# Attention over an image in a fused normalise, project and attend kernel: the first and last tile of an image get other places and another order for turned chunks and split parts

**Trace summary.** The page is one execution under the profiler, slowest core; times in us unless marked ns, Lnnn a source line. Parts: engine busy times, 40 slices in busy tenths (PEclk is TensorE's granted clock), DMA queues, the critical chain, the costliest instruction groups (busy, mean ns, idle before and its releaser), DMA issues.

```text
span 2035.4 us, 31065 instructions
## 1 busy us (share of the span) xinstructions
PE 1920.5 (94%) x9656; PEld 1620.7 (80%) x9656; DVE 1198.6 (59%) x2244; ACT 896.9 (44%) x1283; POOL 898.9 (44%) x516
## 2 busy tenths in 40 slices
PE   1789989999999999999988998999999999999997
PEld 1678878888888888888766787888888888888885
DVE  8976656565656555655559666555454555555542
ACT  1654443444344444444447443344444344434442
POOL 0245524444344444444444552444445443444453
PEclk9889989999999999999989999999999999999998
DMA  6022234444545545455472232344444444444443
GB/s 235 32 72 74 66 84 124 128 111 131 130 131 124 139 98 139 113 141 131 130 254 76 83 89 51 90 108 121 126 114 127 108 119 98 120 121 120 116 117 83
DMA packets 223146, 232.74 MB, mean 114 GB/s; under 512 B 21504, under 2 KB 189696, under 8 KB 223104
## 3 DMA queue, kind: packets, MB, share of 16 engines
q1 hardware_dynamic: 223104, 232.23, 42.4%
HBM read 72.76 MB, written 25.17 MB: 48 GB/s over the span
## 4 chain that ended last, share of the span: by engine, by line
PE 86%; issue 4%; DVE 3%; POOL 2%; DMA 2%; ACT 1%; SPq 1%; POOLq 0%; DVEq 0%; ACTq 0%
PE ps L779 51%; PE ps L846 23%; PE ps L847 11%; DVE x_blk L989 1%; DMA x_img<-in_x_dram 1%; PE ps L857 1%; SPq L423 1%; POOL h_lo L267 1%; POOL pt_lo L292 1%; POOL w_lo L286 1%; DMA pt_raw<-probs 1%; SPq L362 0%; DVE max_part L1307 0%; ACT e_img L598 0%; DMA w_raw<-in_w_proj_dram 0%
## 5 line engine op out<-in xcount | busy, mean ns | idle before, releaser
L292 POOL TENSOR_TENSOR pt_lo<-pt_raw,pt_hi 128x1024 fp32r<-128x1024 f32 x256 | 619.4, 2437 | 813.2 <-ACT pt_hi L633 813.2
L846 PE MATMUL ps<-v_hl,pt_hi 128*128 128x512 f32 x2048 | 734.3, 402 | 10.7 <-POOL pt_lo L292 10.7
L1098 DVE TENSOR_SCALAR_CACHE_REDUCE probs<-ps 128x512 f32<-128x512 f32 x512 | 352.2, 691 | 542.3 <-PE ps L779 525.2
L847 PE MATMUL ps<-v_hl,pt_lo 128*128 128x256 f32 x2048 | 576.1, 281 | 0.0
L846 PEld LDWEIGHTS ps<-v_hl,pt_hi 128*128 128x128 f32 x2048 | 386.1, 189 | 103.7 <-issue 11.3
L779 PE MATMUL ps<-k_hi,q_hi 128*128 128x512 f32 x1024 | 402.5, 393 | 14.1 <-DVE probs L1098 14.1
L633 ACT CAST pt_hi<-pt_raw 128x1024 fp32r<-128x1024 f32 x256 | 267.1, 1044 | 333.7 <-DMA pt_raw<-probs 317.5
L779 PE MATMUL ps<-k_hi,q_lo 128*128 128x512 f32 x1024 | 401.3, 392 | 0.0
L779 PE MATMUL ps<-k_lo,q_hi 128*128 128x512 f32 x1024 | 400.8, 391 | 0.0
L847 PEld LDWEIGHTS ps<-v_hl,pt_lo 128*128 128x128 f32 x2048 | 388.6, 190 | 0.6
L1109 DVE STREAM_TRANSPOSE probs<-probs 128x1024 f32<-128x1024 f32 x256 | 318.9, 1246 | 116.0 <-ACT probs L626 101.9
(11 more groups left out here) (129 smaller groups left out, 2167.5 us busy)
## 6 DMA issues: line engine op xcount, KB each, us to landing
pt_raw<-probs SPq DMA_DIRECT2D x1024, 128.0 KB, 2.7
x_res<-in_x_dram SPq DMA_DIRECT2D x96, 256.0 KB, 3.3
x_img<-in_x_dram SPq DMA_DIRECT2D x16, 1024.0 KB, 10.6
out_dram<-y_out SPq DMA_DIRECT2D x64, 256.0 KB, 2.5
x_blk<-in_x_dram SPq DMA_DIRECT2D x28, 512.0 KB, 3.8
q_scratch<-lin SPq DMA_DIRECT2D x32, 256.0 KB, 2.0
q_raw<-q_scratch SPq DMA_DIRECT2D x64, 128.0 KB, 2.5
w_raw<-in_w_proj_dram SPq DMA_DIRECT2D x2, 1280.0 KB, 10.2
```

What stands on the lines that cost most here:

```text
L292: nc.gpsimd.tensor_tensor(pt_lo[:, place(c)].rearrange("p m (a j) -> p m a j", a=NQ), pt_raw[:, c].rearrange("p a m j -> p m a j"), pt_hi[ ...
L846: nc.tensor.matmul(bank, pt_hi[:, place(c), k], v_hl[:, m], start=(m == 0), stop=False)
L847: last = nc.tensor.matmul(bank[:, 0:TC], pt_lo[:, place(c), k], v_hl[:, m, 0:TC], start=False, stop=(m == NT - 1))
L1098: nc.vector.tensor_scalar(score_cols(j), ps[:, S_BANK + j % RING_S], SCALE, None, ALU.mult, ALU.max, accum_out=blk_max[:, j:j + 1]).then_i ...
```

**Timings so far.**

| what | value |
|---|---|
| median of three runs | 2035.58 us |
| the profiled execution: its time, its span | 2037.15 us, 2035.4 us |
| TensorE busy; VectorE; ScalarE; GpSimd | 1920.5 us; 1198.6; 896.9; 898.9 |
| share of TensorE in the chain that ended last | 86% |
| cast of a chunk to `pt_hi` (ScalarE), mean of 256 | 1044 ns |
| subtraction of a chunk to `pt_lo` (GpSimd), mean of 256 | 2437 ns |
| turning a chunk (VectorE), mean of 256 | 1246 ns |
| moving a quarter chunk, issue to landing, median of 1024 | 2.7 us |
| granted TensorE clock from 282 to 288 us of the span, and mean of the span | 0.52, 0.982 |

**Computes.**

```python
def layer(x, q_w1, q_g1, q_b1, ...):        # x: group-normalised, (2, 512, 4096)
    g_vec = jnp.mean(jax.nn.softmax(xf, axis=2) * xf, axis=2)
    kv_in = jnp.concatenate([g_map, xf], axis=1)      # g_map: g_vec at every position
    q = _proj(_proj(xf, q_w1, q_g1, q_b1), q_w2, q_g2, q_b2)
    k = _proj(_proj(kv_in, k_w1, k_g1, k_b1), k_w2, k_g2, k_b2)
    v = _proj(kv_in, v_w, v_g, v_b)
    sim = jnp.einsum('bcn,bcm->bnm', q, k) * tc ** (-0.5)
    attn = jax.nn.softmax(sim, axis=-1)
    ctx = jnp.einsum('bnm,bcm->bcn', attn, v)
    return _proj(ctx, o_w, o_g, o_b)
x = x + layer(_gn(x), ...)
# _proj: 1x1 convolution, then gain and bias per channel, then relu
```

**Modification.** The first tile's turned chunks 0 to 2 go to memory of their own (`turned_first`, over the places of `pt_hi`), its fourth to the free slot 0 of `probs`; VectorE mixes the first four score copies of the second tile with the turns of the first, and those copies wait for the turns. First and last tile split their chunks in the order 0, 1, 2, 3, and the context product waits for one chunk at a time. The last tile uses the three places in another rotation. Output rows 2 and 3 of an image's last block have memory of their own (`y_last`, over a part of `pt_raw`).

```diff
         probs = sb("probs", [P, NCH + 1, CHUNK])
+        with ExitStack() as region:
+            sb("pt_raw_gap", [P, 3 * CHUNK], F32, region)
+            y_last = sb("y_last", [P, 2, BLK], F32, region)
+            sb("pt_lo_gap", [P, (NCH - 1) * CHUNK], F32, region)
+            turned_first = sb("turned_first", [P, NCH - 1, CHUNK], F32, region)
...
-        def place(c):
-            return c % (NCH - 1)
-
-
-        def split_before(c):
-            return (1, 0, 2, 3).index(c)
+        ORDER, PLACES = (1, 0, 2, 3), (0, 1, 2, 0)
+        EDGE_ORDER, LAST_PLACES = (0, 1, 2, 3), (1, 2, 0, 1)
+
+
+        def place(c, last=False):
+            return (LAST_PLACES if last else PLACES)[c]
+
+
+        def split_before(c, edge=False):
+            return (EDGE_ORDER if edge else ORDER).index(c)
+
+
+        def turned_place(c, first=False):
+            return turned_first[:, c] if first and c < NCH - 1 else probs[:, c % (NCH - 1) if first else c]
+
+
+        def out_row(co, last=False):
+            return y_last[:, co - 2] if last and co >= 2 else y_out[:, co % 2]
...
-            def pt_low(t, chunks):
+            def pt_low(t, chunks, first=False, last=False):
                 for c in chunks:
-                    pool.wait_ge(pt_hi_done, t * NCH + split_before(c) + 1)
-                    nc.gpsimd.tensor_tensor(pt_lo[:, place(c)].rearrange("p m (a j) -> p m a j", a=NQ),
+                    at = place(c, last)
+                    pool.wait_ge(pt_hi_done, t * NCH + split_before(c, first or last) + 1)
+                    nc.gpsimd.tensor_tensor(pt_lo[:, at].rearrange("p m (a j) -> p m a j", a=NQ),
                                             pt_raw[:, c].rearrange("p a m j -> p m a j"),
-                                            pt_hi[:, place(c)].bitcast(F32).rearrange("p m (a j) -> p m a j", a=NQ),
+                                            pt_hi[:, at].bitcast(F32).rearrange("p m (a j) -> p m a j", a=NQ),
                                             ALU.subtract)\
                         .then_inc(pt_split, 1)
...
                 t = (b * NBLK + blk) * TPB + i
-                pt_low(t, (3,))
-                pt_low(t + 1, (1, 0, 2))
+                pt_low(t, (3,), first=first)
+                if before_last:
+                    pt_low(t + 1, (0, 1, 2), last=True)
+                else:
+                    pt_low(t + 1, (1, 0, 2))
...
-                pt_low(b * NT, (1, 0, 2))
-                step(b, 0, 0)
+                pt_low(b * NT, (0, 1, 2), first=True)
+                step(b, 0, 0, first=True)
...
                 for i in range(1, TPB - 1):
-                    step(b, NBLK - 1, i)
+                    step(b, NBLK - 1, i, before_last=i == TPB - 2)
...
-            def move_turned(t, c):
+            def move_turned(t, c, edge, first=False):
                 sp.wait_ge(turned, START + t * NCH + c + 1)
                 sp.sem_inc(raw_free, 1)
-                sp.wait_ge(pt_split, START + t * NCH - NCH + split_before(c) + 1)
+                sp.wait_ge(pt_split, START + t * NCH - NCH + split_before(c, edge) + 1)
                 for a in range(NQ):
 
                     sp.dma_start(pt_raw[:, c, a].rearrange("p m j -> p (m j)"),
-                                 probs[a * QUAD:(a + 1) * QUAD, c].rearrange("j (r f) -> j r f", r=NQ))\
+                                 turned_place(c, first)[a * QUAD:(a + 1) * QUAD].rearrange("j (r f) -> j r f", r=NQ))\
                         .then_inc(pt_in[c], 16)
...
-            def store_out(b, blk, co):
+            def store_out(b, blk, co, last=False):
                 sp.wait_ge(y_ready, START + (b * NBLK + blk) * NC + co + 1)
                 sp.dma_start(out[bass.ds(b, 1), co, :, bass.ds(blk * BLK, BLK)]
-                             .rearrange("b p n -> p (b n)"), y_out[:, co % 2])\
+                             .rearrange("b p n -> p (b n)"), out_row(co, last))\
                     .then_inc(y_stored[co], 16)
                 if co + 2 < NC:
                     load_res(b, blk, co + 2)
 
...
-                turn_tile(b * NT, lambda: load_q(b, 2, 0), lambda co: None)
-                step(b, 0, 0, more_images)
+                turn_tile(b * NT, lambda: load_q(b, 2, 0), lambda co: None, edge=True, first=True)
+                step(b, 0, 0, more_images, first=True)
...
             def kv_weights_high(b, pair):
+                for co in range(2, NC):
+                    act.wait_ge(y_stored[co], START + b * (16 * NBLK))
                 act.wait_ge(wv_scaled, b * NPAIR + pair + 1)
                 cols = bass.ds(pair * W_COLS, W_COLS)
                 nc.scalar.copy(w_hi[:, :, cols], w_raw[:, NWQ:, cols]).then_inc(wkv_hi_done, 1)
@@ -627,10 +652,11 @@
                                      bias=neg_max[:, parity:parity + 1],
                                      accum_out=row_sums[:, parity, c:c + 1]).then_inc(probs_ready, 1)
 
-            def pt_high(t, c):
+            def pt_high(t, c, last=False):
+                free = (-2, -1, 0, 1) if last else (0, -2, -1, 1)
                 act.wait_ge(pt_in[c], START + t * (16 * NQ) + 16 * NQ)
-                act.wait_ge(pv_done, START + t * NCH + (0, c + 1 - NCH, c + 1 - NCH, 1)[c])
-                nc.scalar.copy(pt_hi[:, place(c)].rearrange("p m (a j) -> p m a j", a=NQ),
+                act.wait_ge(pv_done, START + t * NCH + free[c])
+                nc.scalar.copy(pt_hi[:, place(c, last)].rearrange("p m (a j) -> p m a j", a=NQ),
                                pt_raw[:, c].rearrange("p a m j -> p m a j")).then_inc(pt_hi_done, 1)
...
-            def project_out(g, co):
+            def project_out(g, co, last=False):
                 act.wait_ge(o_ready, START + g * NC + co + 1)
-                act.wait_ge(y_stored[(co + 2) % NC], START + g * 16 + (16 if co >= 2 else 0))
-                nc.scalar.activation(y_out[:, co % 2], ps[:, O_BANK - co % 2], ACT.Relu,
+                if co < 2 or not last:
+                    act.wait_ge(y_stored[(co + 2) % NC], START + g * 16 + (16 if co >= 2 else 0))
+                nc.scalar.activation(out_row(co, last), ps[:, O_BANK - co % 2], ACT.Relu,
                                      bias=aff[:, OB + co:OB + co + 1], scale=aff[:, OG + co:OG + co + 1])\
                     .then_inc(o_relu, 1)
...
+                if last and i == TPB - 2:
+                    pt_high(t + 1, 0, True)
+                    pt_high(t + 1, 1, True)
+                    ctx_part_out(t, i % 2)
+                    pt_high(t + 1, 2, True)
+                else:
+                    pt_high(t + 1, 1)
+                    ctx_part_out(t, i % 2)
+                    pt_high(t + 1, 0)
+                    if not last:
+                        q_high((i + 1) % 2, g * (TPB // 2) + (i + 3) // 2, (t + 2) * NJ)
+                    pt_high(t + 1, 2)
...
-                pt_high(t, 3)
...
-                    project_out(g, co)
+                    project_out(g, co, True)
...
                     exponential(b * NT, 0, c)
+                pt_high(b * NT, 0)
                 pt_high(b * NT, 1)
-                pt_high(b * NT, 0)
...
-            def context(t, parity, c):
+            def context(t, parity, c, first=False, last=False):
                 if c == 0:
                     pe.wait_ge(ctx_ready, START + t + 1 - RING_CTX)
-                pe.wait_ge(pt_split, START + t * NCH + max(c, 1) + 1)
+                pe.wait_ge(pt_split, START + t * NCH + (c if first or last else max(c, 1)) + 1)
+                at = place(c, last)
                 bank = ps[:, CTX_BANK + parity]
                 for k in range(KT):
                     m = c * KT + k
-                    nc.tensor.matmul(bank, pt_hi[:, place(c), k], v_hl[:, m], start=(m == 0), stop=False)
-                    last = nc.tensor.matmul(bank[:, 0:TC], pt_lo[:, place(c), k], v_hl[:, m, 0:TC],
+                    nc.tensor.matmul(bank, pt_hi[:, at, k], v_hl[:, m], start=(m == 0), stop=False)
+                    last = nc.tensor.matmul(bank[:, 0:TC], pt_lo[:, at, k], v_hl[:, m, 0:TC],
                                             start=False, stop=(m == NT - 1))
                 last.then_inc(pv_done, 1)
...
-            def copy_scores(t, j):
-
-                if j % 2 == 0 and j // 2 + 1 < NCH:
+            def copy_scores(t, j, second=False):
+
+                if second and j % 2 == 0:
+                    dve.wait_ge(turned, START + t * NCH - NCH + j // 2 + 1)
+                elif j % 2 == 0 and j // 2 + 1 < NCH:
                     dve.wait_ge(pt_in[j // 2 + 1], START + t * (16 * NQ))
                 if j == 0:
                     dve.wait_ge(max_ready, START + t)
@@ -1098,10 +1134,12 @@
                 nc.vector.tensor_scalar(score_cols(j), ps[:, S_BANK + j % RING_S], SCALE, None, ALU.mult,
                                         ALU.max, accum_out=blk_max[:, j:j + 1]).then_inc(scores_copied, 1)
 
-            def turn(t):
+            def turn(t, second=False):
 
                 for c in range(NCH):
```

(81 more changed lines are left out.)

**Outcome.** The edit saved 1.0% of the run time.

The changed kernel takes 2014.26 us (median of four runs, 2011.27 to 2016.83) against 2036.16 us for the kernel before beside it: 21.9 us less, ratio 0.9896 with the interval 0.988 to 0.9912. The profiled execution took 2011.69 us, with a span of 2009.9 us. That is among the quicker of its runs, and the profiled execution before, at 2037.15 us, among the slower, so the two traces differ by 25.5 us.

A forecast was written before the change was run, and what follows sets the result against it. TensorE was taken to bound the kernel, busy 1920.5 of 2035.4 us. First tiles 13.6, last tile 6.6 and boundary 4 summed to 24 us saved, giving 2011 us, range 2003 to 2019.

The forecast's parts named there:

- First tile: Each image's first tile: the 7.21 us stop before the second tile's scores nearly vanishes; net 6.8 us an image, 13.6 in all.
- Last tile: Last tile at the program's end: order 0, 1, 2 removes the 5.23 us context stop and 1.3 us slow clock, 6.6 us.
- Boundary: Between the images: the next weights' load starts earlier, behind image blocks in flight, 3 us; freed output rows add 1 us.
- the freed output rows: Between the images: output rows with memory of their own bring 1 us.
- The end of the program: At the program's end the output rows bring nothing, as the third residual addition waits for its input anyway.
- The feared low clock through all edge tiles: Context products of all four edge tiles: new short stops keep TensorE's clock low, about 9 us each, time near 2045 us.

The follow-up runs named there:

- the second trace of the changed kernel: The changed kernel run once more with nothing edited, beside a kernel before of 2036.33 us: 2015.92 us, ratio 0.9902.

**Why the prediction was right, and where a term was too large.**

**What the time came from.** The main cause of the 21.9 us is that TensorE no longer stands still at the first and the last tile of each image. By the traces, the two first tiles became 6.44 and 6.08 us shorter, the program's last tile 6.28 us and the boundary between the images 2.42 us; the steady tiles did not change (689.26 and 689.25 us).

**First tile: 6.8 us an image was forecast.** The step was: a score copy no longer waits for landed chunks, so the 7.21 us stop goes with most of its slow clock, and short stops of about 2.7 us come in front of the context product. Measured: 6.44 and 6.08 us. In the first image the stops were 2.80 us, in four parts (1.11, 0.29, 0.93 and 0.47 us) instead of the two that were counted; in the second they were the two that were counted, 1.12 us for the first chunk and 1.58 us for the fourth. The clock, at 0.61 and 0.88 in the old stretch, stayed at 1.00. The sum behind the 6.8 us does not close: about 10 us for the old stop with its slow clock, less 2.7 us, makes 7.3 us. Measured, the old stop with its slow clock was 9.24 us (7.21 and 2.03), and less 2.80 us that is the 6.44 us: the terms as written would have missed by 0.9 us, and the 6.8 that was put down missed by 0.4. What the forecast did not say is that neither half of the change does it. With the new order but the old memory, the kernel took 2025.71 us and the stop before the scores was 7.3 us; with the new memory but the old order it took 2025.53 us and the stop stood before the context product, 6.95 us, with matmuls of 0.63 us instead of 0.39 for about 4 us behind it. The chunks arrive one after another through one queue; early scores only help if the work behind them can start on the first chunk.

**Last tile: 6.6 us was forecast at the program's end.** The step was that waiting for one chunk, taken in order of arrival, removes the 5.23 us stop and its slow clock. Measured: 6.28 us, with a stop of 0.41 us. With the last tile put back alone, the kernel took 2025.94 us and the stop was 5.41 us. The forecast put this down to the order, and that step was incomplete: its size came out because the change also rotates the places. With the new order in the old places the stop was 3.70 us and the last tile's stretch 42.04 us (43.37 us before, 37.09 us with the whole change), so the order alone gave 1.3 us and the rotation on top of it 4.9 us. In its old place the first chunk's split must wait until the preceding tile's context product is over. The rotation without the new order was not run, so it is not shown what it would give alone.

**Boundary: 4 us was forecast, 1.8 to 2.4 us came in the two traces of the changed kernel.** (The two runs that edit only the first tile, with the same code here, had 2.6 and 3.2 us.) This is the term that was mis-sized. The mechanism was right: the next image's weights hold up this stretch, since ScalarE casts them before it finishes the last tile's context, and in the trace the chain to the first output matmul runs through their load and these two steps. Counted from the start of the last tile's scores, their load was issued 5.2 us earlier (30.3 us instead of 35.5), but took 8.12 us instead of 4.88 behind image blocks issued just ahead of it, so ScalarE could start on them only 1.9 us earlier; 3 us had been counted. From 1013 to 1019 us the DMA engines were busy without a break, at a share of 1.05 (length, busy time of TensorE, its weight loads, VectorE, ScalarE and GpSimd with counts, granted clock, DMA share, GB/s):

```profile
1012.97:1018.97 6.00, 4.11 (x18) 3.49 (x18) 2.55 (x11) 0.00 (x0) 1.91 (x1) 0.78 1.05 388
```

That TensorE's context product does not set it, the second trace of the changed kernel shows: its context product ended 2.0 us earlier still, and the first output matmul did not come earlier. The 1 us counted for the freed output rows is not there: the part of the boundary behind the first output matmul, where they would act, took 16.3 and 16.4 us in the two traces with shared rows and 15.8 to 16.4 us in the six with rows of their own.

**The end of the program: nothing was forecast for the output rows, and next to nothing came.** With the rows shared and the rest of the change kept, the kernel took 2010.24 us, no more than with them (2014.26 and 2015.92 us; why it was less is not shown). Where the output products ran at the same low clock, the end took 15.01 us shared and 14.70 us not.

**The sum.** 13.6 + 6.6 + 4 = 24 us were forecast; 12.5 + 6.3 + 2.4 = 21.2 us stand in the touched stretches, and the medians moved by 21.9 us. The feared low clock through all edge tiles, put at 9 us for each of four and a time near 2045 us (four times 9 us on 2011 us is 2047 us, before any gain is lost), did not come: stops of 0.3 to 1.6 us in the first tiles left it at 1.00.

**What to carry to other kernels.**

Where a pipeline starts or drains, take the buffers and the order of the steady loop apart: the steady loop has slack that the edges don't have. Ask of the first wait not only what it waits for but how many pieces, in which order they arrive, and whose place each needs; where only one of these was put right, the stop stayed where it was or moved on to the next product, as the two halves here showed. Then look for a transfer that the earlier finish will now collide with: at the boundary it gave back 3.2 of 5.2 us.

**What the runs showed of the hardware.**

VectorE's subtraction for `q_lo` took 2.40 us in the new first tile (1.46 us before the change), where it begins 0.26 us after a GpSimd subtraction of 2.38 us does; of its 64 executions the shortest took 0.42 us and the median 0.70 us. In the timeline after:

```profile
280.67 2.38 POOL L311 TENSOR_TENSOR pt_lo<-pt_raw,pt_hi 128x1024 fp32r<-128x1024 f32 x1 [1.07 <-ACT pt_hi L659]
280.93 2.40 DVE L1185 TENSOR_TENSOR q_lo<-q_raw,q_hi 128x256 fp32r<-128x256 f32 x1 [2.48 <-ACT q_hi L645]
```

The Trainium skill, GPSIMD Engine Reference, Key points, says that GpSimd shares its SBUF interfaces with VectorE, with contention for VectorE instructions that read two SBUF inputs. This one reads two, and the trace agrees. In each of the eight traces, 62 of its 64 executions began while a GpSimd operation was under way, and every one of them ended 0.28 to 0.29 us after that operation's end, however long that was; the other two began just ahead of one and took 0.42 us. So, here, it did not share time with GpSimd but waited the operation out. Twelve VectorE operations (`v_tmp`) with one of their two inputs in PSUM also ran beside GpSimd subtractions, and all took 0.69 us, as they did alone. In the new first tile the wait holds up the score copies behind it and so the second tile's exponentials.

The clock after the same short stops is not the same from one execution to the next. In the first 4 to 4.6 us of the last output products, after two stops of about 1 us, the granted clock was 0.63 in four of the eight traces (the kernel before, the one with output rows shared, the one with only the order new in the first tile, and the changed kernel's second trace; ends of 14.7 to 15.0 us) and 1.00 in the other four (ends of 13.1 to 13.3 us), whatever had been edited. The projections swing in the same way, from 204.2 to 209.8 us: from 52 to 78 us into that stretch the clock was 1.00 in the changed kernel's first trace, the quickest, and 0.83 in that of the kernel with the last tile put back, the slowest. The Trainium skill, TensorE: Matmul & The Clock Gate, What's actually happening, says that the number of slow matmuls at a kernel's start differs from run to run of one kernel; the traces here show the like for those behind stops in its middle and at its end. Runs of one kernel spread accordingly, 2033.2 to 2038.1 us before and 2011.3 to 2017.6 us after, and an edit worth under 2 us has to be read from its own stretch in the trace.

Two of the sixteen stretches of steady tiles took 686.5 and 686.9 us instead of 688.8 to 689.4, with the same code. Why, these runs don't show.
